# A fused early-fusion layer: layer-norm statistics moved from VectorE to ScalarE, a last list of 14 blocks in place of 7 + 8, and the rank step in three wide products

## The diff under test

The statistics of both layer norms are no longer made by VectorE (`bn_stats`, `bn_aggr`, two scalings) but by two ScalarE passes over each tile that sum as they go: one for the negative mean, one for the squared deviations from it. GpSimd scales the sum before it takes the power. The rank step makes its running counts in one triangle product and three products with ones, each as wide as the tiles that it concerns, where it had one and six; the three that count rows per expert stay. Behind the loop there is one list of 14 blocks: what is left of an expert is a padded block of the table only if there are rows, the list is loaded once, after the last entries, and rows for padding are stored before. The table's last entries are stored an iteration earlier. All five orders are new.

```diff
+            def negative_mean(q, b, k, src, done):
+                wait(act, done, q.at(2, b))
+                for m in range(3):
+                    ins = act.activation(squares[0:TM, k // 2, m, :], src[0:TM, m, :], ACT.Copy, scale=-1.0 / D, accum_out=negm[0:TM, k, m:m + 1])
+                ins.then_inc(done, 1)
+
+            def squared_deviations(q, b, k, src, ready, done):
+                wait(act, done, q.at(2, b))
+                wait(act, ready, q.at(2, b + 1))
+                for m in range(3):
+                    ins = act.activation(squares[0:TM, 2 + k // 2, m, :], src[0:TM, m, :], ACT.Square, bias=negm[0:TM, k, m:m + 1],
+                                         accum_out=rstd[0:TM, k, m:m + 1])
+                ins.then_inc(done, 1)
...
-            def stats_of(q, b, k, src, chain_sem, aggregated, done, slope, offset):
-                for m in range(3):
-                    ins = dve.bn_stats(stats[0:TM, k, m, :], src[0:TM, m, :])
-                ins.then_inc(chain_sem, 1)
-                settle(chain_sem, q.at(2, b + 1))
-                for m in range(3):
-                    ins = dve.bn_aggr(mv[0:TM, k, m, :], stats[0:TM, k, m, :])
-                ins.then_inc(aggregated, 1)
-                wait(dve, aggregated, q.at(2, b + 1))
-                dve.tensor_scalar(rstd[0:TM, k, :], mv[0:TM, k, :, 1], slope, offset, ALU.mult, ALU.add)
-                dve.tensor_scalar(negm[0:TM, k, :], mv[0:TM, k, :, 0], -1.0, None, ALU.mult).then_inc(done, 1)
...
-            def rstd_of(q, b, k, ready, chain_sem, done):
+            def rstd_of(q, b, k, ready, chain_sem, done, slope, offset):
                 wait(pool, ready, q.at(2, b + 1))
+                pool.tensor_scalar(rstd[0:TM, k, :], rstd[0:TM, k, :], slope / D, offset, ALU.mult, ALU.add).then_inc(chain_sem, 1)
+                wait(pool, chain_sem, q.at(4, 2 * b + 1))
                 pool.tensor_tensor(rstd[0:TM, k, :], rstd[0:TM, k, :], power[0:TM, :], ALU.pow).then_inc(chain_sem, 1)
...
                 elif name == "rank":
                     wait(pe, s_hot, q.at(2, b + 1))
-                    R_, T_, N_ = to[0:TM, 0:3 * NE], to[0:TM, 3 * NE:4 * NE], to[0:16, 4 * NE:4 * NE + 1]
+
+                    R_, N_ = to[0:TM, 0:4 * NE], to[0:16, 4 * NE:4 * NE + 1]
                     mm(R_, upper[0:TM, 0:TM], hot[0:TM, :, 0, :], True, False)
-                    mm(R_[:, NE:2 * NE], ones[0:TM, 0:TM], hot[0:TM, 0, 0, :], False, False)
-                    mm(R_[:, 2 * NE:3 * NE], ones[0:TM, 0:TM], hot[0:TM, 0, 0, :], False, False)
-                    mm(R_[:, 2 * NE:3 * NE], ones[0:TM, 0:TM], hot[0:TM, 1, 0, :], False, True)
                     for m in range(3):
-                        mm(T_, ones[0:TM, 0:TM], hot[0:TM, m, 0, :], m == 0, m == 2)
+                        mm(R_[:, (m + 1) * NE:], ones[0:TM, 0:TM], hot[0:TM, m:m + 1, 0, :].broadcast_to([TM, 3 - m, NE]), False, m == 2)
                     for m in range(3):
                         last = mm(N_, hot[0:TM, m, :, :].rearrange("p k e -> p (k e)"), ones[0:TM, 0:1], m == 0, m == 2)
...
-    PART = LAST_FULL + 7
-    TAIL_BLOCKS = 7 + NE
-    TRASH = PART + NE
-    TABLE = 128
+    TAIL_BLOCKS = 7 + NE - 1
+    TRASH = LAST_FULL + TAIL_BLOCKS
+    TABLE = 144
...
             def first_tail_loads():
-                load_tail_table(LAST_FULL, 7, 0, s_tbt)
+                sp.wait_ge(s_tabd, 16 * NP)
+                sp.wait_ge(s_part_stored, 16)
+                load_tail_table()
                 for z in range(2):
                     for b in range(2):
                         sp.wait_ge(s_scat[z][b], 96 * (NP // 2))
                 sp.wait_ge(s_tbt, 32)
+                sp.wait_ge(s_pad, 16 * NE)
                 for t in range(4):
                     tail_rows_load(t)
...
 POOL_ORDER = (
-    "addy:1:0@-1 addy:1:1@-1 badd:2@-6 rstd:1@0 scanin@-1 tscat@-2 scat:1@-2 rstdf:0@-1 rstdf:1@-1 "
-    "badd:0@-5 addy:0:0@0 badd:1@-5 addy:0:1@0 rstd:0@1 scat:0@-1 "
+    "badd:0@-5 rstdf:1@-1 rstd:0@1 badd:1@-5 addy:0:0@0 rstd:1@1 addy:0:1@0 addy:1:0@0 addy:1:1@0 "
+    "scat:0@-1 tscat@-1 scanin@0 scat:1@-1 badd:2@-5 rstdf:0@0 "
 )
...
 DVE_ORDER = (
-    "result:0@-1 conv:0:0@1 hid:6@-1 scan0@0 hid:7@-1 scan1@0 scan2@0 scan3@0 dAlo:1@-4 "
...
+    "mixAlo:1@1 mixClo:1@1 hid:8@-1 hfev:0:0@0 pool:14@2 hid:9@-1 hfev:0:1@0 bgk:2@-4 pool:15@2 "
...
 ACT_ORDER = (
-    "gtanh:0@-1 yzev:0:1@0 mlpAhi:1@-1 bsm:0@-4 mlpChi:1@-1 bAhi:1@-4 ysc:2@-5 bAhi:2@-4 bst:0@-4 "
...
+    "normf:0@-1 poolev:0@1 dAhi:2@-5 mlpAhi:0@-1 silu:11@-2 mlpChi:0@-1 bAhi:0@-4 meanf:1@-1 csilu:0:2@0 "
+    "bst:2@-5 bAhi:1@-4 mean:0@1 bChi:0@-4 silu:0@-1 devf:1@-1 dev:0@1 inev:1:2@0 yzev:0:0@0 "
...
```

More of the change, by code:

```diff
@@ L21 @@
 PE_ORDER = (
[10 rows of a table removed]
[10 rows of a table added]
 )
 DVE_ORDER = (
[11 rows of a table removed]
[10 rows of a table added]
 )
 ACT_ORDER = (
[8 rows of a table removed]
[9 rows of a table added]
 )
 POOL_ORDER = (
-    "addy:1:0@-1 addy:1:1@-1 badd:2@-6 rstd:1@0 scanin@-1 tscat@-2 scat:1@-2 rstdf:0@-1 rstdf:1@-1 "
-    "badd:0@-5 addy:0:0@0 badd:1@-5 addy:0:1@0 rstd:0@1 scat:0@-1 "
+    "badd:0@-5 rstdf:1@-1 rstd:0@1 badd:1@-5 addy:0:0@0 rstd:1@1 addy:0:1@0 addy:1:0@0 addy:1:1@0 "
+    "scat:0@-1 tscat@-1 scanin@0 scat:1@-1 badd:2@-5 rstdf:0@0 "
 )
 SP_ORDER = (
[4 rows of a table removed]
[4 rows of a table added]
 )
 HI_ORDER = (
-    "norm:0@0 mixAhi:0@0 mixAhi:1@0 poolev:0@1 yzev:0:1@0 yzev:1:1@0 mixAhi:1@1 poolev:0@2 csilu:1:0@1 "
-    "yzev:1:1@1 mixAhi:1@2 inev:1:0@2 silu:3@1 yzev:1:1@2 mixChi:0@3 mixAhi:1@3 "
+    "dev:0@0 mean:1@0 mixAhi:0@0 poolev:0@1 yzev:0:0@0 yzev:0:1@0 yzev:1:1@0 poolev:0@2 dev:0@2 "
+    "silu:1@0 dsev@1 mlpAhi:0@1 dev:0@3 yzev:0:0@2 gtanh:0@1 mixChi:0@3 "
 )
@@ L138, in build @@
     LAST_FULL = 3 * NG
-    PART = LAST_FULL + 7
-    TAIL_BLOCKS = 7 + NE
-    TRASH = PART + NE
-    TABLE = 128
+    TAIL_BLOCKS = 7 + NE - 1
+    TRASH = LAST_FULL + TAIL_BLOCKS
+    TABLE = 144
     assert 3 * TM == L and L - IMG == txt.shape[1] and C == 12 and 4 * TM == BLK and 2 * TOK == 3 * NP * BLK and NE == 8
-    assert TRASH + 16 <= TABLE and w_gate.shape[2] == D
+    assert TRASH + 32 <= TABLE and w_gate.shape[2] == D
     x_rows = x.rearrange("b c h w -> (b c) h w")
@@ L196, in build @@
         res = sb("res", [P, 2, 3, D])
-        stats = sb("stats", [P, 4, 3, 6])
-        mv = sb("mv", [P, 4, 3, 2])
+        squares = sb("squares", [P, 4, 3, D], BF16)
         rstd = sb("rstd", [P, 4, 3])
@@ L224, in build @@
         pick = sb("pick", [P, 2, 3, NE])
-        hot = sb("hot", [P, 3, 2, NE], BF16)
+        hot = sb("hot", [P, 4, 2, NE], BF16)
         rb = sb("rb", [P, 3, NE])
@@ L230, in build @@
         base = sb("base", [P, NE])
-        c16 = sb("c16", [16, 16])
+        c16 = sb("c16", [16, 20])
         ent = sb("ent", [16, 4])
+        part_ent = sb("part_ent", [16, 4])
+        part_slot = sb("part_slot", [16, 1], U32)
         slot = sb("slot", [16, 1], U32)
@@ L281, in build @@
         GA, GC, BIN, BCV, BDT, BDS, SGB, USC, XPC = 0, 1, 4, 7, 13, 14, 15, 18, 20
-        REM, RBASE, DONE, TRS, THR, K432, VALID, T1, T2, T3, EF, PF, KF = range(13)
+        REM, RBASE, DONE, TRS, THR, K432, VALID, PARTS, T1, T2, T3, EF, PF, KF, LEFT, LIMIT, BEFORE, SPARE = range(18)
         gu = ctx.enter_context(nc.psum_tensor("gu", [P, 4, 512], F32))
@@ L312, in build @@
         s_tokens = sem("tokens_in_h")
[L313 to L316, removed]
+        s_mean, s_var, s_rstd_c, s_rstd, s_norm = (sem(n) for n in (
+            "negative_mean", "squared_deviations", "rstd_chain", "rstd_and_shift", "normalised"))
+        s_meanf, s_varf, s_rstdf_c, s_rstdf, s_normf = (sem(n) for n in (
+            "mlp_negative_mean", "mlp_squared_deviations", "mlp_rstd_chain", "mlp_rstd_and_shift", "mlp_normalised"))
         s_mixAhi, s_mixAlo, s_mixChi, s_mixClo = (sem(n) for n in ("mixA_hi", "mixA_lo", "mixC_hi", "mixC_lo"))
@@ L341, in build @@
         s_add = sem("block_added")
-        s_padu, s_pad, s_tbt, s_ptbt = (sem(n) for n in ("pad_rows_placed", "pad_rows_stored", "full_blocks_table_loaded",
-                                                         "part_blocks_table_loaded"))
+        s_left, s_part_stored = sem("part_entries_chain"), sem("part_entries_stored")
+        s_padu, s_pad, s_tbt = (sem(n) for n in ("pad_rows_placed", "pad_rows_stored", "last_blocks_table_loaded"))
         s_tail = [sem(f"last_rows_loaded{k}") for k in range(TAIL_ROWS)]
@@ L509, in load_table @@
                 if j.m is None and j.c == 0:
-                    sp.wait_ge(s_init, 48)
+                    sp.wait_ge(s_init, 64)
                 at = j.at(3)
@@ L538, in store_constants @@
                 sp.wait_ge(s_initc, 3)
-                sp.dma_start(table[:, :], eb[:, 0, 0:4]).then_inc(s_init, 16)
+                sp.dma_start(table[0:LAST_FULL, :], eb[0:LAST_FULL, 0, 0:4]).then_inc(s_init, 16)
```

(111 more changed lines are left out.)

## What the kernel has to compute

```python
def layernorm(x): return (x - mean(x)) / sqrt(var(x) + 1e-5)

# x (64,12,224,224), txt (64,128,192), float32
h = sum over 16x16 patches of x, times channel_weights   # (64,196,192)
h = concatenate([h, txt], axis=1)                        # (64,324,192)
h = h + mixer(layernorm(h))      # a second layer norm inside (ln_g, ln_b), W_in, a
                                 # causal convolution of 4 taps, silu, a scan over the
                                 # tokens of each image with 16 states, W_out
x = layernorm(h)
probs = softmax(x @ router_w)    # 8 experts, each token goes to its best two
routed = sum of gate * ((silu(x @ w_gate[e]) * (x @ w_up[e])) @ w_down[e])
shared = silu(x @ ws_gate) * (x @ ws_up) @ ws_down       # 192 -> 768 -> 192
h = h + alpha * shared + (1 - alpha) * routed            # alpha = sigmoid(x @ sg_w + sg_b)
```

## The kernel as it stood

| | |
|---|---|
| median of the runs | 2566.71 us |
| the profiled execution's own time | 2569.51 us |
| its span | 2567.8 us |
| TensorE busy | 2345.0 us (91%) |
| TensorE weight loads | 2215.1 us (86%) |
| VectorE busy | 2180.6 us (85%) |
| ScalarE busy | 1395.1 us (54%) |
| GpSimd busy | 1415.8 us (55%) |
| DMA | 426.36 MB, 166 GB/s over the span |

### Profiler output for the unedited kernel

How to read it: one execution, slowest core, us unless ns; L and a number is a source line. 1 busy time by engine, 2 the same in 40 slices (tenths; PEclk the granted TensorE clock), 3 DMA queues, 4 the chain that set the end, 5 groups by cost and what they waited for, 6 DMA issues and landing times.

```text
span 2567.8 us, 51781 instructions
## 1 busy us (share of the span) xinstructions
PE 2345.0 (91%) x15899; PEld 2215.1 (86%) x15899; DVE 2180.6 (85%) x7361; ACT 1395.1 (54%) x3381; POOL 1415.8 (55%) x1471
## 2 busy tenths in 40 slices
PE   3588999999999999999999999999999999996772
PEld 2477889999999999999999999999999999995662
DVE  4688999999999999999999999999999998863441
ACT  0455456656665655665655665665566655543441
POOL 1133336555555565666655555565566655665565
PEclk9589999999999999999999999999999999998885
DMA  5455456666666666666666666666666664456761
GB/s 173 145 176 183 158 171 172 180 176 176 171 168 182 169 171 178 174 175 176 176 177 175 175 164 179 180 165 174 178 174 182 168 179 125 110 120 179 187 174 27
DMA packets 349432, 426.36 MB, mean 166 GB/s; under 512 B 58737, under 2 KB 313282, under 8 KB 335590
## 3 DMA queue, kind: packets, MB, share of 16 engines
q1 hardware_dynamic: 256604, 355.15, 43.4%
q0 software_dynamic: 86688, 65.95, 16.5%
q10 hardware_dynamic: 5866, 1.95, 0.3%
HBM read 330.99 MB, written 96.11 MB: 166 GB/s over the span
## 4 chain that ended last, share of the span: by engine, by line
PE 46%; DVE 30%; issue 9%; DMA 6%; POOL 4%; ACT 2%; SPq 1%; ACTq 1%; DVEq 0%; POOLq 0%
PE gu L1493 17%; PE misc L1493 14%; PE acc L1493 12%; DVE pooled L1089 4%; DMA out_dram<-y,idx 4%; DVE conv L1118 3%; DVE hid L1281 3%; POOL out_dram L800 2%; DVE res L1287 2%; PE misc L1515 2%; DMA ring<-in_x_dram 2%; POOL out_dram L763 2%; PE misc L1595 2%; DVE gsc L1223 1%; DVE stats L1099 1%
## 5 line engine op out<-in xcount | busy, mean ns | idle before, releaser
L763 POOL DMA_INDIRECT out_dram<-y,idx x360 | 586.7, 1630 | 175.5 <-issue 108.9
L748 POOL DMA_INDIRECT expert_rows<-xnf,pos x384 | 385.8, 1005 | 178.8 <-issue 113.5
L1493 PE MATMUL acc<-dnw,hid 128*108 128x192 f32 x2304 | 441.5, 330 | 0.0
L1089 DVE TENSOR_REDUCE pooled<-ring 128x28 f32<-128x448 f32 x672 | 396.4, 610 | 44.0 <-DMA ring<-in_x_dram 42.7
L725 POOL TENSOR_TENSOR rstd<-rstd,power 108x3 f32<-108x3 f32 x128 | 142.8, 1116 | 523.4 <-DVE negm L1107 523.4
L1493 PEld LDWEIGHTS acc<-dnw,hid 128*108 128x108 f32 x2304 | 367.2, 174 | 6.5
L1118 DVE SCALAR_TENSOR_TENSOR conv<-xin,taps,conv 128x324 f32<-128x324 f32 x576 | 324.3, 563 | 15.7
L1493 PE MATMUL gu<-mlpA_hi,upA_hi 128*128 128x324 f32 x768 | 284.6, 371 | 0.3
L1493 PE MATMUL misc<-actw,conv 128*108 128x224 f32 x1152 | 244.9, 359 | 7.2 <-ACT conv L897 5.7
L1493 PE MATMUL gu<-mlpC,upC_lo 128*128 128x324 f32 x768 | 239.3, 312 | 0.0
L1493 PE MATMUL gu<-mlpA_hi,upA_lo 128*128 128x324 f32 x768 | 238.9, 311 | 0.0
(11 more groups left out here) (291 smaller groups left out, 6289.4 us busy)
## 6 DMA issues: line engine op xcount, KB each, us to landing
ring<-in_x_dram SPq DMA_DIRECT2D x1344, 112.0 KB
wb<-expert_weights SPq DMA_DIRECT2D x105, 1152.0 KB, 6.3
rows<-expert_rows SPq DMA_DIRECT2D x93, 330.8 KB
out_dram<-res SPq DMA_DIRECT2D x64, 243.0 KB
out_dram<-y,idx POOLq DMA_INDIRECT x420
expert_weights<-wb SPq DMA_DIRECT2D x8, 768.0 KB, 8.3
expert_rows<-xnf,pos POOLq DMA_INDIRECT x384, 3.3
h<-in_txt_dram SPq DMA_DIRECT2D x64, 81.0 KB
```

The costliest lines, as they stand in the source:

```text
L748: pool.indirect_dma_start(xs[:, :], bass.IndirectOffsetOnAxis(ap=pos[0:TM, q.z, b, 3 * r + m:3 * r + m + 1], axis=0), xnf[0:TM, q.z, b, m, ...
L763: pool.indirect_dma_start(out_rows, bass.IndirectOffsetOnAxis(ap=idx[0:TM, j.z, n, t:t + 1], axis=0), y[0:TM, p, t, :], None, compute_op=A ...
L1089: dve.tensor_reduce(pooled[:, tile, 2 * G * j:2 * G * (j + 1)], ring[:, c % RING, :].rearrange("p (t k) -> p t k", k=PATCH), AX_X, ALU.add ...
L1493: return nc.tensor.matmul(dst, w, m, start=start, stop=stop)
```

## On the chip

New time over old: 1.0138, so slower.

The changed kernel takes 2604.24 us (2592.08 to 2610.11, four runs) against 2566.62 us: 1.0138 times the time before, interval 1.0116 to 1.0161. By the medians it is 37.6 us slower (35 us by the ratio, which is formed from all runs), where 2541 us were predicted and 2572 us was the upper end. The profiled execution took 2604.13 us, its span is 2602.4 us, 34.6 us longer than the span before.

A forecast was written before the change was run, and what follows sets the result against it. The prediction took TensorE to bound the kernel where most of the change acts, and GpSimd's chain of adds at the end. Its sum was 2566.7 - 12 (rank products) - 10.5 (one block less) - 3 (new orders) = 2541 us, range 2510 to 2572.

The forecast's parts named there:

- The rank step: In the loop, three of six small rank products per image go, others widen, at 73 ns each: -12 us on TensorE.
- the term for the new orders: In the loop, VectorE's relief against ScalarE's added passes under the new orders: -3 us net, with a wide band.
- The way to the slower side: In the loop, 24 extra ScalarE passes delay silus and evacuations; TensorE loses 38 us over 32 pairs: 2582 us; slower 0.16.
- A lower clock by itself: TensorE's granted clock, 0.98 in the loop, is lower by itself; a theory formed after the measurement, with no chance given.
- The end: Behind the loop, GpSimd's chain of adds into the output sets the time; one block less is -10.5 us.
- no new wait: Behind the loop, loading the list only after the last table entries was expected to add no wait.
- VectorE's relief: In the loop, statistics leaving VectorE can't return more than the 1.2 us per pair that TensorE idles.

## Review

### Why the prediction was wrong

The forecast was 2541 us, 25 us faster; measured were 2604 us, 38 us slower.

**The main cause is one step's place in VectorE's new order.** It puts the result of image 1 behind a run of eleven patch sums, and the ring that feeds these holds seven chunks. VectorE waits there for loads (63.0 us in 1400 us, 0 before), the result comes late, and TensorE, whose next block product needs the accumulator bank that the result reads, stands idle: 27.0 us in 20 pairs, against 2.9 us before. With only that step moved ahead of the run the changed kernel took 2555.3 us instead of 2604.2 us, which is 49 us back, more than the whole loss. The pair went from 71.76 to 69.94 us. Half of these 1.82 us was TensorE's idle time (1.89 us per pair down to 1.04, from 1400 less 1363.2 and less 1379.1 us busy), the other half its busy time (69.9 down to 68.9 us per pair). That half is the clock: the changed kernel spent 38 of the 1400 us at half clock, which is about 19 us of work lost or 1 us per pair, and with the result ahead it spent none. A like run, seven sums drawn together ahead of the result in the kernel before, with no ScalarE pass added, made that kernel 2876 us long and the same wait 164.6 us.

What is not separated is how much of the delay comes from the waits for chunks and how much from the sums' own time, eight sums of 0.6 us: moving the result takes it out of both. In the pair that was read, the waits alone, 3.0 us, were more than TensorE's 1.24 us. With the run opened so that the waits for chunks went, TensorE's wait for the result went too, but VectorE then stood 58.8 us for the router's product and the kernel took 2588.9 us.

**The step that failed is the term for the new orders, "I count the new orders at -3 us net".** What stood in its place was a loss of 49 us, from where one step had been put. The sum took durations and busy shares from the rows and gave the order a small term, as if a kernel at 98% TensorE could only lose or win the 1.2 us per pair that TensorE idled. The order is a dependency list, and the diff showed the run: `pool:18@2` to `pool:7@3`, eleven sums of 0.6 us, against `RING = 7`, with `result:1@-1` last. Before, only five sums (chunks 16 to 20, with a statistics step between) stood in front of the result, which the ring can hold, and those of the later pair came behind it, nearly all one by one between other steps. I had neither counted the run nor asked what stood behind it.

**With that step moved, the rest of the change gained 11 us of the 25 forecast**: 2555.3 us against 2566.4 us for the kernel before in the same series.

**The way to the slower side was named, by the wrong mechanism.** I wrote that the 24 added ScalarE passes would make silus and evacuations (ScalarE's reads of TensorE's banks) late, at 2582 us. TensorE's waits in the changed kernel name nothing of ScalarE's; they name the result and the one-hot rows, both VectorE's. ScalarE's lateness is seen one step off: VectorE waits 32.2 us for its `bhid`, where it had no such wait before. With the result ahead of the run 16.3 us of that were left, and the kernel was faster than before the change, so it does not carry the loss. But ScalarE is not free either: twelve further passes of 0.35 us per pair cost 52 us with the result behind the run and 61 us with it ahead, by new waits for the MLP's silus and for low parts (what VectorE takes off a value when its rounded part is split from it). What the 24 passes of the change cost by themselves is open. With the statistics back on VectorE the new order took 2719 us and, with the result ahead, 2712 us, but at places that I chose, and VectorE then held up the MLP's low parts. So these two do not price the move of the statistics.

**A lower clock by itself is refuted.** It was back at 1.00 when the wait was gone. What brings it down is open. The sum of idle time does not: with the mean passes doubled and the result ahead, TensorE idled 54 us of 1400 and was never at half clock; with the result behind the run and single passes it idled 37 us and was there for 38 us. The longest wait does not either: with the run opened, TensorE idled 32 us, its longest wait was 1.1 us, and it ran at half clock for 27 us, in eight places.

**The rank step was mis-sized.** Predicted were -12 us from three products of 73 ns per image; alone it measured 0.9983 (0.9972 to 0.9995), some 4 us. Busy time per product, 73 ns, was too high a price: in the timeline six narrow products stand 0.37 us before the next step's and three wide ones 0.22 us, so three fewer are 0.15 us per image or 10 us over 64, an estimate. The rest did not reach the time either: TensorE's busy time per pair fell by only 0.1 us (69.0 to 68.9), its waits for the mixer's low parts rose from 0.8 to 3.4 us in 1400, and the pair stayed at 69.86 us against 69.82.

**The end was right in mechanism and too large in size.** The list's adds are serial, 10.55 us per block before and 10.35 us after, and one block fewer took 13 us from them (158.3 down to 144.9 us). But where the forecast had "no new wait", the stretch between the last load of the loop's table and the first add of the list grew from 90.7 to 100.5 us, so the end as a whole gave 4.1 us, not 10.5. In that stretch the chain waits 8.7, 8.7 and 8.8 us for adds to land where a quiet one takes 3.7; before, such waits of 7.4, 10.7 and 7.4 us were there too. The eight stores of padding rows are now made earlier in it (2366 to 2376 us) than before (2393 to 2403 us), but two of the three long waits begin 27 us and more behind them. Why the stretch grew is open.

**VectorE's relief did not shorten the pair**, which fits the forecast that it can't return more than TensorE idles: with the result moved the pair is 69.94 us against 69.82 before, although VectorE was 88% busy instead of 94%. ScalarE's passes and the other orders had changed too, so the relief alone was not measured.

### What to carry to other kernels

Read an order as a list of dependencies: for each long run of steps on one engine, compare its length with the buffers that feed it, and look at the first step behind it that the bounding engine needs. Put that step ahead of the run; here that was worth 49 us although 43 us of VectorE's waits in the run stayed, and opening the run instead was worth 15 us. A change that shifts work from one engine to another and reorders everything is two changes, and a term of -3 us with a wide band for the second is a gap in the sum.

### What the runs showed of the hardware

TensorE's granted clock fell to 0.69 and 0.88 in two stretches of 4 us, the first of which holds most of an idle time of 1.24 us, and stayed at 1.00 one pair later behind a longer one (1.59 us). What the clock cost was as large here as the idle time that went with it: against the kernel with the result ahead of the run, 1.0 us per pair of busy time and 0.8 us of idle time. 54 us of idle time in 1400 us, in waits of up to 1.4 us, went by without any stretch at half clock, and 32 us, in waits of up to 1.1 us, with eight of them.

Six bf16 products of 8 columns, each with its own weight load, took 0.37 us to the start of what followed, and three of 24, 16 and 8 columns 0.22 us: the count set the time, and not the columns.

A ScalarE pass that sums brings a second instruction of 0.19 us that reads the accumulator, but passes of 0.35 us follow each other every 0.35 us (1043.96, 1044.30 and 1044.65 us), so the reads are hidden behind the next pass.
